# A fused cross-attention and mixture-of-experts kernel: rankings, output banks, combinations and opening reordered

### What does this kernel compute?

```python
x = x + attention(layernorm(x), ctx)        # q, k, v with biases, softmax, @ Wo + bo
xt = layernorm(x)                           # rows of the second block
logits = xt @ router_w + router_b
gate = max(softmax(logits)); idx = argmax(logits)
y = gate * (xt @ expert_w[idx] + expert_b[idx])
out = x + y
```

### What was edited?

Rankings: `rows` is split, and its first part, `ranked`, which reads the ranking's bank and updates `filled`, stands ahead of `residual`. Tail: all jobs share a ring of six banks, the four and two of the scores' banks, where sorted tiles had two alternating banks; six `ys` buffers instead of four; combinations six tiles behind instead of three; a slightly different order of jobs. Opening: thirteen matmuls on a zeroed tile come first, the key projection is cut into two jobs, and the jobs of the first two steps, with the vector and scalar work that goes with them, stand in a new order.

```diff
-    XRING, YRING = 6, 4
+    XRING, YRING = 6, 6
+    BEHIND = 6
...
+        idle = sb("idle", [P, 512], BF16)
...
-                plan = [("ctx", 0, 0), ("xT", 0, 0), ("keys", 0, 0), ("q", 0, 0), ("mx", 0, 0), ("ctx", 1, 0)]
+                plan = [("ctx", 0, 0), ("keys", 0, 0), ("xT", 0, 0), ("keys", 0, 1), ("q", 0, 0), ("ctx", 1, 0),
+                        ("v", 0, 0), ("mx", 0, 0), ("xT", 1, 0), ("v", 1, 0), ("keys", 1, 0), ("keys", 1, 1)]
             elif step == -MAXI:
-                plan = [("xT", 1, 0), ("v", 0, 0), ("mx", 0, 1), ("keys", 1, 0), ("q", 1, 0), ("xT", 2, 0),
-                        ("nm", 0, 0), ("v", 1, 0), ("bvo", 0, 0)]
+                plan = [("mx", 0, 1), ("q", 1, 0), ("xT", 2, 0), ("bvo", 0, 0), ("nm", 0, 0)]
...
-                *tiles(2, 3), ("wo", L, 0), ("lg", E, 0), *tiles(3, 5), ("rank", E, 0), *tiles(5, 6), ("x2T", L, 0),
+                *tiles(2, 3), ("wo", L, 0), ("lg", E, 0), *tiles(3, 6), ("x2T", L, 0), ("rank", E, 0),
...
-        order += [p for j in TAIL for p in banks_of(j)]
         bank_of = {j: bank[n % NBANK] for n, j in enumerate(order)}
         before = {j: (order[n - NBANK] if n >= NBANK else None) for n, j in enumerate(order)}
+
+        ring = [bank[(len(order) + n) % NBANK] for n in range(NBANK)] + s_ps[2:RG]
+        ahead = order[-NBANK:] + [None] * (RG - 2)
+        rest_of = [p for j in TAIL for p in banks_of(j)]
+        bank_of |= {j: ring[n % len(ring)] for n, j in enumerate(rest_of)}
+        before |= {j: (ahead + rest_of)[n] for n, j in enumerate(rest_of)}
...
-                    "pv": (S["pv_sb"], 2 * b + k + 1), "bvo": (S["bo2"], 1)}[kind]
+                    "pv": (S["pv_sb"], 2 * b + k + 1), "tile": (S["y_sb"], b + 1), "bvo": (S["bo2"], 1)}[kind]
...
+            g.memset(vaug[:, :, :, DH:2 * DH], 1.0).then_inc(S["vaug_set"], 1)
...
-            g.memset(vaug[:, :, :, DH:2 * DH], 1.0).then_inc(S["vaug_set"], 1)
...
-            act.wait_ge(S["bq"], 16)
-            a.mul(bq_s[:], bq_sb[:], SCALE).then_inc(S["bqs"], 1)
-            act.wait_ge(S["bqs"], 1)
...
-                    elif kind in take:
+                    elif kind in take and (kind, c) != ("keys", 1):
                         take[kind](b)
+                    if (kind, b) == ("ctx", 0):
+                        act.wait_ge(S["bq"], 16)
+                        a.mul(bq_s[:], bq_sb[:], SCALE).then_inc(S["bqs"], 1)
+                        act.wait_ge(S["bqs"], 1)
...
-            def rows(b):
-
-                g, t0, t1 = group_of[b], T * b, T * b + T
+            def ranked(b):
+
+                g = group_of[b]
                 if b == 0:
                     dve.wait_ge(S["sort_c"], 12)
                 dve.wait_ge(S["rank"], b + 1)
...
                 v.tensor_tensor(row_e[:], rank[:, 0:T], filled[g][:].unsqueeze(1).broadcast_to([P, T, NE]),
                                 ALU.add).then_inc(S["row_e"], 1)
                 dve.wait_ge(S["row_e"], 3 * b + 1)
+                v.tensor_tensor(filled[g][:], rank[:, T], filled[g][:], ALU.add).then_inc(S["filled"], 1)
+
+            def rows(b):
+
+                t0, t1 = T * b, T * b + T
+                dve.wait_ge(S["row_e"], 3 * b + 1)
...
-                v.tensor_tensor(filled[g][:], rank[:, T], filled[g][:], ALU.add).then_inc(S["filled"], 1)
...
-                v.tensor_tensor(ys[n % YRING][:].unsqueeze(1), s_ps[2 + n % 2][:, 0:DM].unsqueeze(1),
+                v.tensor_tensor(ys[n % YRING][:].unsqueeze(1), bank_of["tile", n, 0][:, 0:DM].unsqueeze(1),
...
+            v.memset(idle[:], 0.0).then_inc(S["idle"], 1)
...
+                    first_moments(1)
                     take_keys(0)
-                    first_moments(1)
                     dve.wait_ge(S["slots"], 2)
                     v.tensor_reduce(slot_1[:], slot_of[:].rearrange("p a h -> p h a"), AX_X, ALU.add).then_inc(S["pick"], 1)
                     dve.wait_ge(S["pick"], 1)
                     v.tensor_copy(pick[:], slot_1[:].unsqueeze(2).broadcast_to([P, HEADS, SK])).then_inc(S["pick"], 1)
+                    first_moments(2)
                     maxima(0, 0)
-                    first_moments(2)
...
                 if step == -MAXI:
                     maxima(0, 1)
-                    take_keys(1)
...
+                if valid(k - 1):
+                    ranked(k - 1)
...
                 elif kind == "rank":
+                    ranked(n)
                     rows(n)
...
-                    if n >= FIRST[1] + 3:
-                        combine(n - FIRST[1] - 3)
-            for t in range(SLOTS[1] - 3, NT):
+                    if n >= FIRST[1] + BEHIND:
+                        combine(n - FIRST[1] - BEHIND)
+            for t in range(SLOTS[1] - BEHIND, NT):
...
-            def keys(half):
+            def keys(half, m):
 
                 pe.wait_ge(S["wk"], 16)
                 pe.wait_ge(S["ctxT_sb"], CC * (half + 1))
-                for m in range(C):
-                    for c in range(CC):
-                        last = m_(s_ps[C * half + m][:, 0:HB * SK], wk_sb[:, c, m * P:(m + 1) * P],
-                                  ctxT[:, c, half_keys(half)], start=(c == 0), stop=(c == CC - 1))
-                    last.then_inc(S["kT"], 1)
+                for c in range(CC):
+                    last = m_(s_ps[C * half + m][:, 0:HB * SK], wk_sb[:, c, m * P:(m + 1) * P],
+                              ctxT[:, c, half_keys(half)], start=(c == 0), stop=(c == CC - 1))
+                last.then_inc(S["kT"], 1)
...
-                if n >= 2:
-                    pe.wait_ge(S["y_sb"], n - 1)
+                dst = freed(("tile", n, 0))
...
-                    last = m_(s_ps[2 + n % 2][:, 0:DM], xsT[n % 2][:, c * P:(c + 1) * P],
+                    last = m_(dst[:, 0:DM], xsT[n % 2][:, c * P:(c + 1) * P],
...
+            pe.wait_ge(S["idle"], 1)
+            for _ in range(13):
+                m_(s_ps[RG - 1][:], idle[:, 0:P], idle[:], start=True, stop=True)
...
```

More of the change, by code:

```diff
@@ L161, in xattn_moe_kernel @@
         xsT = [sb(f"xsT{n}", [P, DM]) for n in range(2)]
-        names = ("zeroed ident masks parity slots pick vaug_set wq wk wv bk bq bv wo bo router we be bqs bkp bvb "
+        names = ("idle zeroed ident masks parity slots pick vaug_set wq wk wv bk bq bv wo bo router we be bqs bkp bvb "
                  "ctxT ctxT_sb kT kz_act kz_dve xT xT_sb q q_sb "
@@ L215, in banks_of @@
             kind, b, k = j
-            if kind in ("S", "tile", "ctx", "keys"):
+            if kind in ("S", "ctx", "keys"):
                 return []
@@ L751, in _ @@
                     v.tensor_copy(pick[:], slot_1[:].unsqueeze(2).broadcast_to([P, HEADS, SK])).then_inc(S["pick"], 1)
+                    first_moments(2)
                     maxima(0, 0)
-                    first_moments(2)
+                    take_keys(1)
                     continue
@@ L919, in job @@
                 if kind == "keys":
-                    return keys(b)
+                    return keys(b, k)
                 if kind == "mx":
```

### What did one profiled run look like?

How to read it: one execution, slowest core, us unless ns; L and a number is a source line. 1 busy time by engine, 2 the same in 40 slices (tenths; PEclk the granted TensorE clock), 3 DMA queues, 4 the chain that set the end, 5 groups by cost and what they waited for, 6 DMA issues and landing times.

```text
span 209.3 us, 4818 instructions
## 1 busy us (share of the span) xinstructions
PE 169.1 (81%) x1536; PEld 123.8 (59%) x1536; DVE 112.6 (54%) x428; ACT 83.7 (40%) x179; POOL 76.8 (37%) x117
## 2 busy tenths in 40 slices
PE   0798998999997997997997999898979699299000
PEld 0565875766774774774774776557876467177000
DVE  1347764555674773555528368854657753156222
ACT  2224457565753753554455356563123122112000
POOL 3408651404406705703600801816151102771270
PEclk9999999999999998899699699999999999859955
DMA  5999999999999300100100100125457367868444
GB/s 162 264 359 337 391 417 414 416 420 416 417 418 418 125 2 3 50 3 0 50 5 0 50 5 3 50 77 171 136 157 219 127 211 219 226 212 267 154 151 146
DMA packets 23846, 40.12 MB, mean 192 GB/s; under 512 B 3622, under 2 KB 16270, under 8 KB 23822
## 3 DMA queue, kind: packets, MB, share of 16 engines
q1 hardware_dynamic: 17120, 31.02, 40.3%
q10 hardware_dynamic: 5166, 4.60, 7.0%
q0 software_dynamic: 1536, 4.20, 6.7%
HBM read 12.81 MB, written 27.00 MB: 190 GB/s over the span
## 4 chain that ended last, share of the span: by engine, by line
PE 60%; DVE 15%; DMA 9%; issue 8%; POOL 5%; DVEq 2%; POOLq 1%; ACT 0%; ACTq 0%
PE s_ps L889 8%; PE s_ps L1025 8%; PE bank L979 7%; PE bank L909 6%; PE bank L939 6%; PE bank L870 5%; DMA xn<-sorted_y,back 3%; DMA sorted_y<-ys 3%; PE bank L1005 3%; PE bank L966 3%; DVE stats L548 3%; DVE x_sb L610 2%; POOL xn L400 2%; PE s_ps L893 2%; PE s_ps L1015 2%
## 5 line engine op out<-in xcount | busy, mean ns | idle before, releaser
L480 ACT ACTIVATE probs<-s_ps 77x512 f32<-77x512 f32 x64 | 32.7, 591 | 24.2 <-PE s_ps L893 24.2
L1025 PE MATMUL s_ps<-we_sb,xsT 128*128 x120 | 34.5, 412 | 7.3 <-DVE ys L731 6.2
L574 DVE TENSOR_REDUCE smax<-bank 128x4 f32<-128x308 f32 x64 | 26.1, 470 | 24.9 <-PE bank L870 24.7
L325 POOL TENSOR_TENSOR rstd<-mv,minus_half 128x2 f32<-128x2 f32 x8 | 5.7, 710 | 69.9 <-DVE mv L554 69.9
L1025 PEld LDWEIGHTS s_ps<-we_sb,xsT 128*128 128x128 f32 x120 | 21.6, 201 | 11.5 <-issue 9.1
L488 ACT COPY xsT<-s_ps 128x256 f32<-128x256 f32 x30 | 11.1, 374 | 35.8 <-PE s_ps L1015 35.8
L889 PE MATMUL s_ps<-qT,kz 32*77 32x256 f32 x256 | 25.1, 427 | 0.0
L400 POOL DMA_INDIRECT xn<-sorted_y,back x16 | 15.4, 961 | 25.7 <-DMA sorted_y<-ys 21.4
L369 POOL DMA_INDIRECT sorted_x<-xn,row x16 | 16.2, 1015 | 9.5 <-DVE row L674 6.1
L731 DVE TENSOR_TENSOR ys<-s_ps,be_sb 128x256 f32<-128x256 f32 x30 | 12.7, 423 | 12.8 <-PE s_ps L1025 12.2
L909 PE MATMUL bank<-probs,vaug 77*32 77x256 f32 x256 | 17.1, 385 | 1.5 <-DVE filled L670 1.5
(11 more groups left out here) (116 smaller groups left out, 263.4 us busy)
## 6 DMA issues: line engine op xcount, KB each, us to landing
sorted_x<-zeros SPq DMA_DIRECT2D x18, 1024.0 KB, 18.2
xs<-sorted_x SPq DMA_DIRECT2D x30, 128.0 KB, 2.2
sorted_y<-ys ACTq DMA_DIRECT2D x30, 128.0 KB, 2.3
x_sb<-in_x_dram SPq DMA_DIRECT2D x8, 256.0 KB, 7.1
we_sb<-in_L_ffn_expert_w_dram SPq DMA_DIRECT2D x8, 256.0 KB, 6.2
out_dram<-x_sb SPq DMA_DIRECT2D x7, 256.0 KB, 2.3
be_sb<-in_L_ffn_expert_b_dram SPq DMA_DIRECT2D x8, 128.0 KB, 6.0
ctx_sb<-in_ctx_dram ACTq DMA_DIRECT2D x2, 231.0 KB
```

What stands on the lines that cost most here:

```text
L480: a.activation(probs[:, n % U].rearrange("p r s -> p (r s)"), s_ps[r][0:SK, :], ACT.Exp).then_inc(S["exp"], 1)
L574: v.tensor_reduce(smax[:, i, 4 * r:4 * r + 4], bank_of["mx", b, k][:, 0:4 * SK].rearrange("p (h k) -> p h k", k=SK), AX_X, ALU.max).then_i ...
L1025: last = m_(s_ps[2 + n % 2][:, 0:DM], xsT[n % 2][:, c * P:(c + 1) * P], we_sb[:, c, bass.ds(e, 1), :], start=(c == 0), stop=(c == C - 1))
```

### How long did it take before?

| what | before |
|---|---|
| time, median of 3 | 211.89 us (211.59 to 212.75) |
| the profiled execution | 211.03 us, its span 209.3 us |
| granted TensorE clock, mean | 0.933 |
| TensorE matmul busy | 169.1 us (81%) |
| VectorE, ScalarE, GpSimd busy | 112.6, 83.7, 76.8 us |
| TensorE's waits for VectorE's `filled` | 4.4 us (transposes, 3 times), 1.5 us (weighted values, once) |
| a sorted tile's four expert matmuls at 177.8 us | 1.08 us |
| last bias addition of a sorted tile | 194.1 us |
| gathers of the last group | 197.1 to 204.3 us |

### Faster or slower?

New time over old: 0.922, so faster.

The changed kernel took 195.09 us (194.8 to 196.56), the kernel before, timed beside it, 211.74 us: a ratio of 0.922, 95% interval 0.916 to 0.928. The profiled execution's span is 193.1 us against 209.3 us, 16.2 us less, and its mean granted clock 0.956 against 0.933. The times of the kernel before in the last two experiments leave out two executions that took over 1.5% more than its fastest there.

A forecast was written before the change was run, and what follows sets the result against it. The chain of waits was taken to run mostly through TensorE, nearly always busy in the attention steps. Savings of 2.8 + 5.9 + 1 + 6.4 = 16.1 us gave 195.8 us, range 191.5 to 202.0 us.

The forecast's parts named there:

- the opening: Start of the kernel: matmuls ahead of the first key projection, and queries, moments and keys moved forward, save 2.8 us.
- the waits: Attention steps: reading the ranking ahead of the residual removes waits for a bank, 5.9 us.
- the clock: Attention steps: dips of the granted clock follow the gaps that go; only 1 us of some 4 us counted.
- the tail: End of the kernel: combinations three tiles further behind and six banks let VectorE and TensorE run on, saving 6.4 us.
- the warm-up: Start of the kernel: thirteen matmuls on a zeroed tile bring the first key projection to the later pace, saving 1.8 us.
- The fear that denser work would hold the clock near 0.8: Whole kernel: denser TensorE work keeps the granted clock near 0.8 all through, giving 222 us; chance of slower 0.02.

The follow-up runs named there:

- the last two experiments: The changed kernel unaltered, 194.52 us, ratio 0.923; and the changed kernel with sorted tiles back on two alternating banks, 196.20 us, ratio 0.931.

### Why the time fell by 16 us, and where the forecast was off

The main cause: with the ranking's bank read ahead of the residual, TensorE no longer stands idle once in each of four steps, and its clock no longer falls behind those gaps. The steps between the output projections of batches 1 and 5 went from 65.7 us to 55.2 us. That move alone, made in the kernel before, gave the same 55.2 us there and 8.8 us less time (ratio 0.958, interval 0.952 to 0.964).

The forecast was 195.8 us and the time 195.1 us, but that the total agrees so closely is luck, because misses cancel: it was summed from 2.8 us for the opening, 5.9 us for the waits, 1 us for the clock and 6.4 us for the tail, and the traces give 2.0, 6.5, 4.0 and 3.7 us, 16.2 us in all.

- **The waits: 5.9 us forecast.** Right in mechanism, a little small. The transpose of the next tile waited for a bank that VectorE freed only behind the residual, 1.46 us each time. A step without the gap takes 14.30 us and one with it but without a dip of the clock 15.96 us, so a gap costs 1.66 us. With all four gaps in place but no dip (TensorE given idle work in them, see the next point) the four steps took 61.73 us, without the gaps 55.20 us: 6.5 us.
- **The clock: 1 us of some 4 us forecast, 4.0 us measured.** This is the step that failed most clearly; the tail's term missed by nearly as much the other way. The forecast discounted the dips because the first of four gaps had none. When nine matmuls whose results nobody reads were put into the gaps of the kernel before, with every wait left in place, each step took 15.96 us at a granted clock of 1.00 and the four together 61.7 us instead of 65.7 us. So the whole 4.0 us hung on the gaps. That the first gap had no dip says only that a gap does not always draw one: a wait of 0.93 us at about 118 us, which the changed kernel still has, was followed by a dip in two traces of the six in which it stands. The Trainium skill, "TensorE: Matmul & The Clock Gate", section "A second HAM failure mode: psum-queue depth-cycling", tells of a kernel whose TensorE idles briefly between groups of matmuls while it cycles through banks, so frequently that its clock swings between half and full rate. The trace agrees in kind, though its gaps are rarer: one of 1.46 us in a step, with windows at 0.50 behind three of four.
- **The opening: 2.8 us forecast, 2.0 us measured.** The 1.8 us set down for the warm-up were too much. The first eight key matmuls did get that much shorter, from 4.32 us to 2.48 us, but with the thirteen warm-up matmuls left out of the changed kernel its first output projection starts only 1.0 us later (0.6 to 1.5 us against four traces with them). TensorE warms up on the first key matmuls anyway: four of them took 2.39 us without the warm-up and 1.28 us with it, and the eight query matmuls 1.73 us in the chain of waits without it. And with the warm-up the queries could not start much earlier than they did, at 11.1 us: ScalarE takes the keys, and behind them the transposed input that the queries need, only once the load of `bk`, the keys' bias, has landed at 9.0 us. The rest of the opening, 1.0 us by forecast and by the traces, came with its new order.
- **The tail: 6.4 us forecast, 3.7 us measured.** The stall did go: group 0's and group 1's first gathers stood 20.6 us apart, and 16.1 us after, with the last bias addition 5.7 us nearer to the first gather. What was left out is that the last store of a sorted tile then runs beside the gathers of group 0: it took 2.85 us where it had taken 1.72 us, and so gave back 1.1 us. In the four traces in which it runs beside them it took 2.85 to 3.78 us, in the four in which they are done 1.72 to 1.74 us. The stretch of interleaved tiles ahead of it was 0.6 us longer in this trace, and 0.5 us shorter in a second one of the same kernel (29.1 us against 29.6 us before), so that this part is scatter. So is up to 1 us of the rest: two kernels whose tail was left as before (the ranking's read alone moved; the gaps alone filled) had the gathers 19.6 and 20.3 us apart, and the second trace of the changed kernel 17.1 us. With the combinations only three tiles behind, the six banks kept, the kernel took 197.3 us and the gathers stood 18.6 us apart. With six behind but two banks it took 196.2 us and they stood 17.4 us apart. From the first gather to the last bias addition, which leaves the store out, it was 17.6 us before (16.6 and 17.3 us in the two kernels with that tail), 15.5 us with six banks but three tiles behind, 13.1 us with six tiles behind but two banks, and 11.0 to 12.0 us in three traces with both. The distance is the larger part; the ring likely adds 1 us or more, but that rests on one trace of the two banks.
- **The fear that denser work would hold the clock near 0.8,** which the forecast named as the way to 222 us, did not come true: three steps with TensorE busy for 14.29 of 14.30 us ran at 1.00.

Open: the ranking alone made the kernel 8.8 us quicker in time against 10.5 us in the traces, and the filled gaps 2.1 us against 4.0 us. Both were timed on a chip on which the kernel before took 209.5 us, 2.2 us less than beside the changed kernel. Dips that fail to come in some executions of the kernel before would account for it. The mean granted clock of its executions there, 0.941 to 0.963 against 0.933 in its trace, speaks for that, but no trace of them shows it.

### What carries over to other kernels?

Where banks are handed out in turn, look for the reader that frees one late because it stands behind other work on its engine, and move that read ahead: here one small read, moved ahead of a residual that waits for a projection, gave 10.5 us in the traces and 8.8 us in the time. Count a gap of TensorE at its own length and at the half-clock time that follows it, even if some of the gaps draw none, and test that by filling the gap with matmuls whose results nobody reads. A combination that waits for a gather belongs so far behind the producers on its engine that the gather has landed; more output banks help less when the same engine's stall also holds up the engine that issues the stores and feeds TensorE: with six banks and the old distance TensorE still stood 2.51 us.

### What did the runs show of the hardware?

- A dip starts late: in the kernel before TensorE idles for 1.45 us, works for 2 us at full clock, and is then at half clock for some 3 us. It is longer than the gap and costs about as much again: 1.4 us on top of 1.66 us.
- The granted clock of the profile reads 1.00 in the first 16 us of the kernel before, although its first key matmuls took 0.54 us each there and later ones 0.28 us (2.27 us for eight in the chain of waits). In the changed kernel, where it reads 1.00 from 1 to 9 us as well, the weight loads of the warm-up matmuls, of 512 columns each, stand 0.43 us apart (1.2 GHz) to beyond 5 us:

```profile
2.08 0.15 PEld L1047 LDWEIGHTS s_ps<-idle 128*128 128x128 bf16 x1 [0.28 <-issue]
...
2.51 0.15 PEld L1047 LDWEIGHTS s_ps<-idle 128*128 128x128 bf16 x1 [0.28 <-issue]
```

  Speed in an opening is to be read from the matmuls' own spacing.
- A store takes longer beside gathers: the last one of a sorted tile took 1.72 to 1.74 us in four traces alone, and 2.85 to 3.78 us in four beside the gathers of group 0.
- A small load can land late: that of `bk`, 1.0 KB, issued at 2.24 us, landed at 9.0 us, and ScalarE's first pass over the keys waits for it.
